# A graph network: half-height groups of products signal through a full-height one, and rotate over three PSUM banks

### Which function is being tuned?

```python
def _L0_gnn_ref(x, edge_index, conv_w, conv_b, lin_w, lin_b):   # three graph convolutions, 3125 nodes, 103125 edges
    h_list = [x]
    for l in range(3):
        hw = h_list[l] @ conv_w[l].T
        agg = segment_sum(hw[src] * norm, dst)
        h_list.append(elu(agg + conv_b[l]) + h_list[l])
    return concatenate(h_list, axis=1) @ lin_w.T + lin_b

def _L1_gnn_ref(x, edge_norm, bases, w_comp, edge_src, edge_dst, edge_type):   # 8 relations out of 4 bases
    W = einsum('rb,bio->rio', w_comp, bases)
    msg = x[edge_src] * edge_norm[:, None]
    agg = segment_sum(msg, edge_type * N + edge_dst).reshape(R, N, -1)
    return einsum('rni,rio->no', agg, W)

x = layernorm(x + _L0_gnn_ref(x, edge_index, ...))
x = layernorm(x + _L1_gnn_ref(x, edge_weight, bases, w_comp, src, dst, edge_type_8))
```

### What does the change do?

A group of products takes its two banks from three (2, 6 and 7), by its number within the set of 14. TensorE waits for the first copy of the group before, no longer for both. The signal `s_sb` is no longer raised by the group's last half-height product but by one more, full-height product over all 128 rows with weights of zero, two columns wide, into unused columns of the group's second bank. Bank 2, which only the last chunk's tiles add to, is opened (set to zero) ahead of that chunk, not ahead of the first.

```diff
+        OCTET_BANKS = ((6, 7), (2, 6), (7, 2))
+        def octet_bank(k, w):
+            return (6, 2)[w] if k % QD == QD - 1 else OCTET_BANKS[k % QD % 3][w]
...
-                        nc.scalar.copy(o, ps[0:BLK, 6 + w, 0:4 * ND].rearrange("p (i m) -> p m i", i=4)).then_inc(s_se, 1)
+                        nc.scalar.copy(o, ps[0:BLK, octet_bank(k, w), 0:4 * ND].rearrange("p (i m) -> p m i", i=4)).then_inc(s_se, 1)
...
                     if k >= 1:
-                        pe.wait_ge(s_se, c * (2 * QD) + 2 * k)
+                        pe.wait_ge(s_se, c * (2 * QD) + 2 * k - 1)
...
-                                last = T.matmul(ps[:, 6 + w, ND * i:ND * i + ND].rearrange("p (b v) -> p b v", b=NB),
+                                T.matmul(ps[:, octet_bank(k, w), ND * i:ND * i + ND].rearrange("p (b v) -> p b v", b=NB),
                                                 hotD[rows_of, k % 2, g, :, t], cols, start=(part == 0), stop=(part == 2))
-                    last.then_inc(s_sb, 1)
+                    T.matmul(ps[:, octet_bank(k, 1), 4 * ND:4 * ND + 2], zeros[:, 0:P], zeros[:, 0:2], start=False, stop=False, skip_group_check=True).then_inc(s_sb, 1)
...
                     opened(0, 2 if rank >= 1 else NB * P)
-                    if rank == 0:
-                        opened(2, NB * P)
...
                 opened(0, NB * P)
+                opened(2, NB * P)
```

### What does the profiler show before the change?

How to read it: one execution, slowest core, us unless ns; L and a number is a source line. 1 busy time by engine, 2 the same in 40 slices (tenths; PEclk the granted TensorE clock), 3 DMA queues, 4 the chain that set the end, 5 groups by cost and what they waited for, 6 DMA issues and landing times.

```text
span 1162.1 us, 24742 instructions
## 1 busy us (share of the span) xinstructions
PE 1039.3 (89%) x9508; PEld 685.9 (59%) x9508; DVE 826.9 (71%) x1700; ACT 436.8 (38%) x1023; POOL 534.2 (46%) x548
## 2 busy tenths in 40 slices
PE   1677888989999999983589999999999999999997
PEld 1565555656544654463456666666666666666665
DVE  4699899886536657898566676776776776766753
ACT  1598888986300120004223233233233232332320
POOL 6043000000077100070477777776776676777761
PEclk9688999989999999996599999999999999999999
DMA  6172000000111010100411221211211111211210
GB/s 164 39 238 90 1 1 1 2 1 1 57 26 26 4 56 1 56 1 25 125 53 54 58 58 53 57 55 51 57 51 53 52 52 53 58 47 55 58 49 25
DMA packets 48949, 57.06 MB, mean 49 GB/s; under 512 B 15559, under 2 KB 39145, under 8 KB 48198
## 3 DMA queue, kind: packets, MB, share of 16 engines
q0 software_dynamic: 16240, 31.95, 9.8%
q1 hardware_dynamic: 32598, 23.47, 7.0%
HBM read 42.10 MB, written 8.49 MB: 44 GB/s over the span
## 4 chain that ended last, share of the span: by engine, by line
PE 71%; DVE 15%; issue 5%; SPq 3%; DMA 3%; ACT 2%; POOL 1%; DVEq 1%; ACTq 0%; POOLq 0%
PE ps L1684 21%; PE ps L1537 20%; PE ps L1663 14%; PE ps L1678 10%; DVE arena L1118 8%; SPq L675 2%; PE ps L1526 2%; PE ps L1691 1%; PE ps L1697 1%; PE ps L1484 1%; DVE hT L1164 1%; POOL arena L848 1%; SPq L733 1%; DMA arena<-x_scratch,arena 1%; DVE work L1161 1%
## 5 line engine op out<-in xcount | busy, mean ns | idle before, releaser
L848 POOL DMA_INDIRECT arena<-x_scratch,arena x437 | 417.2, 955 | 195.8 <-issue 122.6
L1537 PE MATMUL ps<-arena,u 125*128 125x480 fp8e5 (+1 forms) x1575 | 361.8, 356 | 1.2 <-ACT arena L902 1.2
L974 ACT COPY arena<-ps 125x400 f32<-125x400 f32 x364 | 169.2, 524 | 400.7 <-PE ps L1678 386.7
L1684 PE MATMUL ps<-arena,u 125*128 125x448 f32 x650 | 297.1, 540 | 0.0
L1663 PE MATMUL ps<-hT,arena 128*128 128x192 f32 x874 | 225.8, 351 | 11.4 <-DMA arena<-x_scratch,arena 11.4
L1537 PEld LDWEIGHTS ps<-arena,u 125*128 125x128 bf16 x1575 | 153.2, 98 | 108.1 <-ACT arena L902 1.7
L1663 PEld LDWEIGHTS ps<-hT,arena 128*128 128x128 f32 x874 | 148.3, 191 | 97.1 <-issue 68.8
L1118 DVE TENSOR_TENSOR arena<-arena 128x2048 bf16<-128x2048 bf16 (+2 forms) x158 | 189.8, 1260 | 17.1 <-PE ps L1526 14.0
L1526 PE MATMUL ps<-arena 128*128 128x125 bf16 x1256 | 149.0, 232 | 34.8 <-DVE arena L1118 33.0
L1678 PEld LDWEIGHTS ps<-dinv_all,u 64*128 64x128 bf16 x4368 | 108.0, 95 | 119.4 <-issue 104.3
L1329 DVE TENSOR_TENSOR u<-ps,arena 128x512 bf16<-128x512 bf16 x182 | 76.4, 420 | 129.6 <-PE ps L1678 125.3
(11 more groups left out here) (187 smaller groups left out, 685.2 us busy)
## 6 DMA issues: line engine op xcount, KB each, us to landing
arena<-x_scratch,arena POOLq DMA_INDIRECT x437, 2.5
arena<-hT SPq DMA_DIRECT2D x3, 1562.5 KB, 7.1
edge_scratch<-arena SPq DMA_DIRECT2D x5, 403.0 KB, 5.2
arena<-in_x_dram SPq DMA_DIRECT2D x1, 1562.5 KB
dinv_all<-dinv_scratch SPq DMA_DIRECT2D x1, 1562.5 KB, 8.7
h_scratch<-hT SPq DMA_DIRECT2D x1, 1562.5 KB, 7.3
first_term_scratch<-arena SPq DMA_DIRECT2D x1, 1562.5 KB
arena<-first_term_scratch SPq DMA_DIRECT2D x1, 1562.5 KB
```

The source lines that it names most:

```text
L848: nc.gpsimd.indirect_dma_start(out=gat[:, j, :], out_offset=None, in_=x1_d, in_offset=bass.IndirectOffsetOnAxis(ap=idxg[:, j:j + 1], axis= ...
L974: nc.scalar.copy(o, ps[0:BLK, 6 + w, 0:4 * ND].rearrange("p (i m) -> p m i", i=4)).then_inc(s_se, 1)
L1537: return T.matmul(ps[:, agg_bank(l, c), 0:CW[c]], u[0:BLK, s, k, :], region[:, s, 0:CW[c]], start=(first and s == 0 and k == 0), stop=(end ...
L1684: last = T.matmul(ps[:, 5, 0:NB * DN].rearrange("p (b n) -> p b n", b=NB), xb[0:BLK, s, :], sD[half][0:BLK].rearrange("p (b v) n -> p b v ...
```

### What were the times without the change?

| | |
|---|---|
| median of 3 runs | 1158.55 us (1156.8 to 1164.01) |
| the profiled execution | 1163.9 us, span 1162.1 us |
| TensorE products busy (PE) | 1039.3 us, 89% of the span |
| VectorE (DVE) | 826.9 us, 71% |
| GpSimd (POOL) | 534.2 us, 46% |
| ScalarE (ACT) | 436.8 us, 38% |
| group products (L1678) | 4368, from 552.4 to 1125.8 us |
| copies out of PSUM (L974) | 364, mean 524 ns |

### What did the forecast say?

The prediction took TensorE as the bound where the change acts: 1158.5 us, plus 11 us for the new products, less 5 us of waits given back, gave about 1164.5 us, with a range from 1152 to 1175 us.

### What happened to the run time?

The edit cost 0.78% of the run time.

| | before | after |
|---|---|---|
| median, runs taken together | 1160.38 us (16 runs) | 1170.14 us (16 runs) |
| ratio, with its 95% interval | | 1.0078 (1.0055 to 1.0102) |
| span of the profiled execution | 1162.1 us | 1160.4 us |

The change costs 0.78%, about 9 us (0.0078 x 1160). The time of one execution varies by more than that from one to the next, and the profiled execution of after was among its shortest; so the two spans are not compared, only what the traces show inside the stage.

The account below looks back on a forecast made before the run.

Parts of the forecast that it names:

- The small product: Behind each group on TensorE: 182 full-height two-column products add an estimated 0.06 us each of a possible 0.10, 11 us.
- The waits given back: TensorE's 16 waits for ScalarE's copies out of the group banks: nearly all of their 4.7 us should go.
- The strongest way to the other side: On TensorE: the small product vanishes inside the stall behind each group, freed waits come through whole, prologue's included: 1152 us.

### Why was the prediction right in its time and wrong in its sum?

It forecast 1164.5 us, 6 us more than before, from two terms: 182 small products that cost 11 us, and 5 us of waits given back. The kernel came to 1170.14 us against 1160.38 us, 0.78% slower, within the range. That the time lay so near is luck: the two terms together came to about nothing, and the loss came from something for which the prediction had no term.

**The main cause is the place of the loop's code.** TensorE's program arrives in blocks, packets of 16.4 KB by the profile. The new products put 64 more instructions into it ahead of the loop over the chunks, which runs five times, and the loop's start moved towards the end of its block. After each of the four jumps back, TensorE then stood a second time, 4.6 us in four waits on "issue" (time in which it waited for nothing that the profile shows) in the trace after the change, none before. With 192 instructions that do nothing (waits already met, two to an instruction) put ahead of the loop, which gives the start its old place in the block, the changed kernel took 0.9994 of the time of the kernel before; with 256 of them, a whole block, which leaves it where the change had put it (the second stand came in front of the same product as after the change), 1.0087. The work is the same in both, and the place is worth 10.8 us (1.0087 / 0.9994). The prediction had no term for it.

**The small product: right in kind, mis-sized.** The prediction took 0.06 us for each, 11 us in all. In the chain of work a group, its small product and the tile behind it take 0.65 + 0.11 + 0.43 = 1.19 us, where a group and a tile took 0.66 + 0.52 = 1.18 us before (the prediction reads the tile's two rows as two tiles, which leaves its sums as they are). Over the 120 such places of each trace the median from a group's start to the next dense product is 1.107 against 1.085 us, so a product costs 0.022 us, 4 us for 182. Put in alone, with the loop's place kept, it cost 2.6 us, the price of the instructions that do nothing included. The step that failed was the 0.06 us taken as added to the stall that the first tile behind a group already had: nearly all of the new product's 0.11 us lay within that stall, and the tile fell from 0.52 to 0.43 us.

**The waits given back: right.** TensorE's waits for ScalarE's copies (4.7 us in 16 waits between 560 and 1130 us) are gone from the trace after the change. The third bank and the weaker wait alone, without the product, ran in 0.9969 of the time, 3.6 us less, and 5 us were forecast.

**The strongest way to the other side** was that the product vanishes in the stall and the time falls to 1152 us (the 4.7 us of waits alone would make it 1154; the rest, ahead of the chunks, the prediction gave without a row). Its first half nearly happened. With the loop's place kept, gain and price about cancel, 3.6 us against 4 us, and the changed kernel ran in 0.9994 (0.9976 to 1.0012) of the time before with 192 instructions that do nothing in three places, and in 0.9983 (0.9963 to 1.0004) with 192 in two.

**How the 10.8 us divide, and what stays open.** The second stands sum to 4.6 us in the trace after the change and to 6.3 us with 256 instructions that do nothing. Timed runs of equal granted clock bear this out: where the clock over the whole run was 0.950, 0.952 and 0.955, the kernel with 256 took 6.0, 5.4 and 5.9 us more than the one with 192. The rest of the 10.8 us goes with a lower clock: over the timed runs its mean was 0.950 with 256 and 0.956 with 192, and in the two traces the same products took 4.9 us longer with 256, in rounds of the loop at a granted clock of 0.96 and 0.98. That the second stands bring the lower clock about isn't shown. The kernel before, moved by 64 such instructions, had the second stands too (3.4 us in four), kept a clock of 1.00 through its loop in the trace and a mean of 0.955 over its timed runs (0.954 without them), and lost only 2.3 us. The kernel before itself, without second stands, has a round at 0.98 in its trace.

### What carries over to other kernels?

An instruction put ahead of a hardware loop moves the loop's code, and its price can lie in the jumps rather than in its own time: before a small change in such a kernel is judged, it is worth timing once more with its loop put back in place by instructions that do nothing (here the place was worth 10.8 us of 1160). In the profile this shows as a wait on "issue" at every turn of the loop, with all operands ready. A small product put where an engine already stalls should be priced by the stall it shares: read the sequence around it from end to end, not its own row.

### What did the runs show of the hardware?

A jump back cost TensorE a stand of 1.0 to 1.7 us at the first turn, wherever the loop lay (1.71 us after the change, 1.34 before, 1.20 in the changed kernel with 192 instructions that do nothing ahead of the loop, 1.00 in the kernel before with 64). The Trainium skill, "Runtime: NRT & Kernel Launch", section "Instruction fetch mechanics", names such a stall for a jump; these traces agree with it. The same section holds the crossing into the next block to be mostly hidden. Behind a jump it was not: when the first block ended one group, one tile and half a dense product into the loop, the crossing cost 1.34 us more at the first turn, and when it ended 64 instructions later, nothing. Instructions that do nothing (two waits already met in each) aren't free either: where TensorE had nothing else to do, 95 of them took 8.7 us, about 0.09 us each.
